# Stages of a four-layer transformer kernel that begin with batches 0 to 3 inside the stage ahead

**Trace summary.** How to read it: one execution, slowest core, us unless ns; L and a number is a source line. 1 busy time by engine, 2 the same in 40 slices (tenths; PEclk the granted TensorE clock), 3 DMA queues, 4 the chain that set the end, 5 groups by cost and what they waited for, 6 DMA issues and landing times. The chain is left out here.

```text
span 1351.2 us, 22274 instructions
## 1 busy us (share of the span) xinstructions
PE 1086.0 (80%) x8547; PEld 839.1 (62%) x8547; DVE 844.4 (62%) x1959; ACT 605.4 (45%) x1204; POOL 248.3 (18%) x346
## 2 busy tenths in 40 slices
PE   6267776989998677879989988997679951867998
PEld 4234454568983465769867766775358840545997
DVE  4889985864255568542377757787666667864222
ACT  1178883755437447434344434443012213742443
POOL 2264533830001235110000000002310030111000
PEclk9688988999999779979999999999779985986999
DMA  7000000021000000200110000003000000000000
GB/s 237 19 1 1 1 1 1 2 82 44 1 1 1 1 2 1 95 0 1 53 54 1 1 1 0 1 2 125 1 1 1 1 1 0 1 1 1 1 1 16
DMA packets 10953, 25.67 MB, mean 19 GB/s; under 512 B 4104, under 2 KB 8832, under 8 KB 9568
## 3 DMA queue, kind: packets, MB, share of 16 engines
q1 hardware_dynamic: 10848, 24.24, 5.1%
HBM read 23.71 MB, written 0.52 MB: 18 GB/s over the span
## 5 line engine op out<-in xcount | busy, mean ns | idle before, releaser
L1236 ACT ACTIVATE arena<-bank,w_L_ffn_b1T 128x512 f32<-128x512 f32 x192 | 129.6, 689 | 161.4 <-PE bank L1178 161.0
L1273 DVE SCALAR_TENSOR_TENSOR x<-bank,gate_c,x 128x128 f32<-128x128 f32 x192 | 54.1, 344 | 179.3 <-PE bank L1213 175.0
L263 POOL TENSOR_TENSOR norm_rstd<-norm_std,minus_half 128x4 f32<-128x4 f32 x24 | 25.1, 1046 | 645.3 <-DVE norm_std L258 645.3
L1178 PE MATMUL bank<-x_high,w_low 128*128 128x512 f32 x264 | 111.7, 423 | 18.7 <-DVE w_low L1187 17.7
L1213 PEld LDWEIGHTS bank<-bufA,arena 128*128 128x128 f32 x1024 | 120.4, 194 | 2.3
L1213 PE MATMUL bank<-bufA,arena 128*128 128x128 f32 x1024 | 121.2, 277 | 0.0
L1178 PE MATMUL bank<-x_low,w_high 128*128 128x512 f32 x264 | 105.8, 401 | 0.0
L1178 PE MATMUL bank<-x_high,w_high 128*128 128x512 f32 x264 | 105.8, 401 | 0.0
L494 ACT ACTIVATE arena<-arena 128x128 f32<-128x128 f32 x256 | 80.4, 395 | 42.8 <-DVE arena L502 42.8
L2133 ACT ACTIVATE arena<-arena 128x512 f32<-128x512 f32 x64 | 40.3, 630 | 122.9 <-DVE arena L2182 122.9
L1178 PEld LDWEIGHTS bank<-x_high,w_low 128*128 128x128 f32 x264 | 51.5, 195 | 28.5 <-DVE w_low L1187 12.6
(11 more groups left out here) (437 smaller groups left out, 2452.7 us busy)
## 6 DMA issues: line engine op xcount, KB each, us to landing
bufA<-in_L_ffn_w SPq DMA_DIRECT2D x4, 2048.0 KB, 10.2
bufB<-in_L_ffn_W SPq DMA_DIRECT2D x2, 2048.0 KB, 10.2
bufB<-in_L_ffn_Wgu SPq DMA_DIRECT2D x1, 2304.0 KB, 8.5
bufA<-in_L_attn_Wqkv SPq DMA_DIRECT2D x1, 2048.0 KB, 7.8
bufB<-in_L_ffn_Wd SPq DMA_DIRECT2D x1, 1152.0 KB, 10.8
arena<-in_L_attn_Wout SPq DMA_DIRECT2D x1, 1024.0 KB, 9.9
x<-in_x SPq DMA_DIRECT2D x1, 512.0 KB, 3.6
ctxT<-in_ctxT SPq DMA_DIRECT2D x1, 512.0 KB, 4.0
```

Source lines behind the costliest of these rows:

```text
L263: pool.tensor_tensor(rstd[:, c], std[:, c], mhalf[:, c], ALU.pow).then_inc(norm[st]["rstd"].sem, 1)
L1178: m = pe.matmul(bank[:, :], a[:, ws], b[:, c], start=n == 0, stop=n == 2)
L1236: act.activation(m["h"][k % 2][:, f, :], banks[f][:, :], ACT.Gelu, bias=b1[:, c:c + 1]).then_inc(g["hidden"].sem, 1)
L1273: dve.scalar_tensor_tensor(x_blk(4 * t + j), banks[4 + n % 4][:, j * P:(j + 1) * P], gc[:, 4 * t + j, u:u + 1], x_blk(4 * t + j), ALU.mult ...
```

**Old kernel.**

| what | value |
|---|---|
| time, median of 3 runs | 1352.45 us (1351.9 to 1352.82) |
| the profiled execution: its time, its span | 1352.87 us, 1351.2 us |
| PE (matmul) busy | 1086.0 us, 80% |
| PEld (weight load) busy | 839.1 us, 62% |
| DVE busy | 844.4 us, 62% |
| ACT busy | 605.4 us, 45% |
| POOL busy | 248.3 us, 18% |
| mean granted TensorE clock | 0.903 |

**Computes.**

```python
x = x + _L2_attn_ref(_layernorm(x), W_qkv, W_out)         # 32 heads, ALiBi, causal softmax
x = x + _L2_xattn_ref(_layernorm(x), ctx_1024, ctx_1024, ...)  # linear attention, elu(q) + 1, cumulated sums
x = x + _L2_ffn_ref(_layernorm(x), ...)                   # shared expert + top 2 of 8, silu gate, 256 hidden
x = x + _L3_attn_ref(_layernorm(x), ...)                  # attention of 3 to 10 chosen queries per head
x = x + _L3_xattn_ref(_layernorm(x), ctx_1024, W, b)      # part1 = x1 @ W1.T ; part2 = mean of x2 @ W2.T
x = x + _L3_ffn_ref(_layernorm(x), ...)                   # top 1 of 8 experts, gelu, 512 hidden
...
bias = ALIBI_SLOPES[:, None, None] * rel[None, :, :]      # in _L2_attn_ref
scores = jnp.einsum('bhqd,bhkd->bhqk', q, k) / math.sqrt(HEAD_DIM) + bias[None]
```

**Change tried.** From `L2_xattn` to `L3_ffn` each stage now takes statistics, centres, transposes and first products of batches 0 to 3 in the loop of the stage before (functions named `..._ahead_...`), and of batches 4 to 7 after that stage's end. The projections of `L2_xattn` and `L3_attn` are made by halves, in other banks of PSUM, and more of their results leave PSUM through ScalarE. The units of `L2_ffn` go in pairs of experts, so that its last two units are both of batches 4 to 7. Buffers change places: the matrices of `L2_ffn` go to `bufA` and those of `L3_ffn` to `bufB`. The biases are made by ScalarE, four heads in each of eight units of layer 1's experts. The result is stored in two halves.

```diff
+        def biases_act(act, g):
+
+            if g == 0:
+                act.wait_ge(*rel_ready(1))
+                act.wait_ge(*weights("L2_attn"))
+            for h in range(4 * g, 4 * g + 4):
+                o = act.activation(bias[:, h, :], rel, ACT.Copy, scale=W["slopes"][:, h:h + 1])
+            o.then_inc(biases.sem, 1)
...
-            pool.tensor_tensor(rel, rel, causal[:, :], ALU.add).then_inc(*pool_step.next())
-            pool.wait_ge(*pool_step.now())
-            pool.wait_ge(*weights("L2_attn"))
-            pool.tensor_tensor(bias, bc(rel, 1, QH), bc(W["slopes"][:, :], 2, P), ALU.mult).then_inc(biases.sem, 1)
+            pool.tensor_tensor(rel, rel, causal[:, :], ALU.add).then_inc(rel_ready.sem, 1)
...
+            if 4 <= k < 12:
+                biases_act(act, k - 4)
...
+        def layer2_cross_ahead_pe(pe, step):
+            if step == UNITS + 1:
+                pe.wait_ge(*weights("L2_xattn"))
+                pe.wait_ge(*b2g["masked"](2 * UNITS))
+                turn_x_pe(pe, "L2_xattn", 0, 0)
+                project_tokens_half_pe(pe, c2m, 1, W["L2_xattn_Wv"][:, :], ctxT, 0)
+                project_tokens_half_pe(pe, c2m, 4, W["L2_xattn_Wv"][:, :], ctxT, 1)
+            if step == UNITS + 3:
+                for h in range(2):
+                    pe.wait_ge(*b2g["probs"](2 * UNITS - 1 + h))
+                    project_half_pe(pe, c2m, 2 + h, W["L2_xattn_Wk"][:, :], ctxT, h)
+            if step == UNITS + 4:
+                pe.wait_ge(*norm["L2_xattn"]["xn0"](1))
+                project_half_pe(pe, c2m, 0, W["L2_xattn_Wq"][:, :], xnT, 0)
+
+        def layer2_cross_ahead_act(act, step):
+            if step == UNITS + 2:
+                keep_xnT(act, "A", "L2_xattn", 0, 0)
+            if step == UNITS + 4:
+                act.wait_ge(*weights("L2_xattn"))
+                keys_out_act(act, 0)
+                keys_out_act(act, 1)
+
+        def layer2_cross_ahead_dve(dve, step):
+            if step == 4:
+                stats_dve(dve, "L2_xattn", 0)
+            if step == 6:
+                centre_dve(dve, "L2_xattn", 0)
+            if step == UNITS + 3:
+                for h in range(2):
+                    result_out(dve, "V", c2m, h, C2_BANKS[h], c2["v"][:, h * BANK:(h + 1) * BANK], W["L2_xattn_bv"][:, :])
...
+                if u == 0:
+                    turn_x_pe(pe, "L2_xattn", 1, 5)
+                if u == 1:
+                    pe.wait_ge(*norm["L2_xattn"]["xn1"](1))
+                    project_half_pe(pe, c2m, 5, W["L2_xattn_Wq"][:, :], xnT, 1)
+                layer2_experts_ahead_pe(pe, u)
...
+            elu_low_dve(dve, 0)
+            elu_low_dve(dve, 1)
+            stats_dve(dve, "L2_xattn", 1)
+            elu_dve(dve, 0)
+            elu_dve(dve, 1)
             dve.wait_ge(*g["elu"](2))
             mask_batch_keys(dve, c2["qM"][0], c2["qT"], 0).then_inc(g["km_dve"].sem, 1)
-            dve.wait_ge(*g["x_biased"](2))
+            centre_dve(dve, "L2_xattn", 1)
...
+        E2_UNITS = ([(2 * p + e, t) for p in range(3) for t in range(2) for e in range(2)] + [(6, 0), (6, 1)]
+                    + [(7 + e, t) for t in range(2) for e in range(2)])
...
+        def layer2_experts_ahead_pe(pe, u):
+            if u == 7:
+                pe.wait_ge(*c2g["masked"](4 * NB))
+                turn_x_pe(pe, "L2_ffn", 0, 3)
+            if u == 8:
+                experts2_up_pe(pe, 0)
+            if u == 9:
+                pe.wait_ge(*c2g["weighed"](8))
+                experts2_up_pe(pe, 1)
+                pe.wait_ge(*xs["L2_xattn"](7))
+                experts2_down_pe(pe, 0)
+
+        def layer2_experts_ahead_act(act, u):
+            if u == 7:
+                keep_xnT(act, "A", "L2_ffn", 0, 3)
+            if u >= 8:
+                experts2_silu_act(act, u - 8)
+
+        def layer2_experts_ahead_dve(dve, u):
+            if u == 5:
+                stats_dve(dve, "L2_ffn", 0)
+            if u == 6:
+                centre_dve(dve, "L2_ffn", 0)
+            if u == 7:
+                dve.wait_ge(*in_A(96))
+                experts2_weights_dve(dve, 0)
+                split_tokens_dve(dve, "L2_ffn", e2g, 0)
+                experts2_weights_dve(dve, 1)
+            if u == 8:
+                experts2_hidden_dve(dve, 0)
...
+            turn_x_pe(pe, "L2_ffn", 1, 7)
             xnT_ready(pe, "L2_ffn")
             pe.wait_ge(*weights("L2_ffn"))
-            token_logits_pe(pe, g, W["L2_ffn_WrT"][:, :], NE, xnT)
-            pe.wait_ge(*in_B(64))
-            for step in range(1, 20):
-                k = step - 1
+            token_logits_pe(pe, e2g, W["L2_ffn_WrT"][:, :], NE, xnT)
+            for k in range(2, 19):
                 if k < 18:
-                    u, t = divmod(k, 2)
-                    pe.wait_ge(*g["w_split"](u + 1))
-                    if k < 2:
-                        pe.wait_ge(*g["x_split"](k + 1))
-                    for n in range(4):
-                        i = 4 * k + n
-                        if i >= 6:
-
-                            pe.wait_ge(*g["silu" if i % 2 == 0 else "hidden"]((i - 6) // 2 + 1))
-                        up_product(pe, banks[i % 6], u % 2, t, (0, 2, 1, 3)[n]).then_inc(g["up_made"].sem, 1)
-                k = step - 2
-                if k >= 0:
-                    u, t = divmod(k, 2)
-                    pe.wait_ge(*g["hidden"](2 * k + 2))
-                    if k >= 2:
-                        pe.wait_ge(*xs["L2_ffn"](4 * (k - 2) + 4))
-                    elif k == 1:
-                        pe.wait_ge(*g["gate_low"](1))
-                    for j in range(4):
-                        for f in range(2):
-                            o = pe.matmul(banks[6 + k % 2][:, j * P:(j + 1) * P], e2["h"][k % 2][:, f, j * P:(j + 1) * P],
-                                          e2_down[:, u * FI + f * P:u * FI + (f + 1) * P], start=f == 0, stop=f == 1)
-                    o.then_inc(g["down_made"].sem, 1)
+                    experts2_up_pe(pe, k)
+                experts2_down_pe(pe, k - 1)
+                layer3_attention_ahead_pe(pe, k)
...
+        def layer3_attention_ahead_pe(pe, k):
+            if k == 17:
+                pe.wait_ge(*e2g["silu"](34))
+                turn_x_pe(pe, "L3_attn", 0, 0)
+            if k == 18:
+                pe.wait_ge(*weights("L3_attn"))
+                pe.wait_ge(*norm["L3_attn"]["xn0"](1))
+                for n in range(4):
+                    a3_result_pe(pe, 0, n)
+
+        def layer3_attention_ahead_act(act, k):
+            if k == 17:
+                keep_xnT(act, "A", "L3_attn", 0, 0)
+
+        def layer3_attention_ahead_dve(dve, k):
+            if k == 9:
+                layer3_context_dve(dve)
+            if k == 16:
+                stats_dve(dve, "L3_attn", 0)
+                centre_dve(dve, "L3_attn", 0)
...
+            turn_x_pe(pe, "L3_attn", 1, 5)
+            pe.wait_ge(*norm["L3_attn"]["xn1"](1))
+            for n in range(4):
+                if n >= 2:
+                    pe.wait_ge(*a3m.out(n - 2))
+                a3_result_pe(pe, 1, n)
...
+        def layer3_cross_ahead_pe(pe, u, point):
+            if (u, point) == (7, "end"):
+                pe.wait_ge(*a3s["lowered"](3 * NB))
+                pe.wait_ge(*a3s["exped"](4 * NB - 3))
+                turn_x_pe(pe, "L3_xattn", 0, 3)
+            if (u, point) == (8, "end"):
+                pe.wait_ge(*weights("L3_xattn"))
+                mix_pe(pe, 0, 2)
+
+        def layer3_cross_ahead_act(act, u):
+            if u == 7:
+                keep_xnT(act, "A", "L3_xattn", 0, 3)
+
+        def layer3_cross_ahead_pool(pool, u):
+            if u == 5:
+                rstd_pool(pool, "L3_xattn", 0)
+                add_bias_pool(pool, "L3_xattn", W["L3_xattn_b"][:, :], c3_biased, 0)
+
+        def layer3_cross_ahead_dve(dve, u):
+            if u == 5:
+                stats_dve(dve, "L3_xattn", 0)
+            if u == 6:
+                centre_dve(dve, "L3_xattn", 0)
+            if u == 7:
+                dve.wait_ge(*in_B(64))
+                experts_weights_dve(dve, m3g, m3_w1, 0)
+                experts_weights_dve(dve, m3g, m3_w1, 1)
+            if u == 8:
+                mix_add_dve(dve, 0, 2)
+                stats_dve(dve, "L3_ffn", 0)
+
+        def layer3_cross_pe(pe):
+            turn_x_pe(pe, "L3_ffn", 0, 1)
+            turn_x_pe(pe, "L3_xattn", 1, 6)
+            experts_up_pe(pe, m3g, 0)
+            pe.wait_ge(*norm["L3_ffn"]["xn0"](1))
+            mix_pe(pe, 1, 5)
+            experts_up_pe(pe, m3g, 1)
+            experts_down_pe(pe, m3g, m3, m3_w2, "L3_ffn", 0)
+
+        def layer3_cross_act(act):
+            keep_xnT(act, "A", "L3_ffn", 0, 1)
+            keep_xnT(act, "A", "L3_xattn", 1, 6)
...
+        def layer3_cross_dve(dve):
+            stats_dve(dve, "L3_xattn", 1)
+            centre_dve(dve, "L3_ffn", 0)
+            centre_dve(dve, "L3_xattn", 1)
+            split_tokens_dve(dve, "L3_ffn", m3g, 0)
```

(145 more changed lines are left out.)

305 lines of the change are left out of this document (163 added, 142 removed).

**Forecast.** Expert stages with TensorE running without pause and the seams between stages, where it mostly waits, were taken to set the end. Seam gains less the loop's cost, 3 + 9 + 5 + 18 - 2 = 33 us, gave 1319 us, between 1308 and 1332.

**Outcome.** Faster: a run takes 1.8% less time than it did.

| | before | after |
|---|---|---|
| median time, us | 1352.63 (1351.9 to 1353.19) | 1328.78 (1326.14 to 1330.57) |
| ratio, 95% interval | | 0.9822 (0.9803 to 0.9841) |
| span of the profiled execution, us | 1351.2 | 1326.0 |
| PE / DVE / ACT / POOL busy, us | 1086.0 / 844.4 / 605.4 / 248.3 | 1081.3 / 831.4 / 623.6 / 240.8 |

The kernel is 23.9 us faster, 1.8%; 33 us were predicted. Where faster is taken to mean by at least 2%, this counts as the same, which had a chance of 0.02; the 0.94 on faster was too sure. The engines' busy time hardly moved.

What follows compares the result with a forecast made beforehand.

Steps and rivals of the forecast that it cites:

- The biases were off the path and stay off it: Making of the biases: claimed to be off the path before and after the change, with no gain in the sum.
- The seam from layer 2's attention to the cross attention, 3 us won: From the copy ending layer 2's attention to the keys' ELU, 12.4 us before: 3 us taken as won.
- The seam into layer 2's experts, 9 us won: From the cross attention's last x to the third unit of up products, 22.0 us before: 9 us taken as won.
- The seam into layer 3's projections, 5 us won: From statistics behind layer 2's experts to the last projection's first eviction, 16.3 us before: about 11 remain, 5 won.
- The seam over layer 3's cross attention into its experts, 18 us won: From layer 3 attention's last output product to the fourth unit of up products, 52.2 us before: 34 remain, 18 won.
- The attention's loop gives back 2 us: Attention loop ahead of the seam over layer 3's cross attention: claimed to give back 2 us of the gain.
- The way in which the prediction thought the kernel might end slower: Four loops ahead of seams each lose 9 to 10 us, 38 together, against 35 won: 1355 us; chance of slower 0.04.

**Why the prediction came out 10 us too low.**

The main cause of the measured gain is as predicted: the stages' early start at the seams. With the seams alone, and the biases as before, the kernel was 1.6% faster (1332.5 against 1354.2 us). Behind layers 0 and 1 the change won 29.7 us where 33 us were forecast, but that nearness is partly luck: three errors in the terms nearly cancelled. Most of the rest of the miss, 4.5 us in the two traces, lies in layers 0 and 1.

- *"The biases were off the path and stay off it."* Wrong. GpSimd's single 128 x 4096 product held up a 128 x 64 product of the gate on VectorE, which took 7.11 us in place of 0.22 us; the additions to x, the next weights and TensorE waited behind it. With the change of the biases alone the kernel took 1345.2 us, 7.2 us less. The prediction gave the biases no price and showed no row for them; the wait was in the trace of before, where TensorE stood for 11.63 us (4.74 us with the change).
- *The seam from layer 2's attention to the cross attention, 3 us won.* Up to the first masked scores 8.3 us were won (17.9 to 9.6 us). The cross attention's loop, now with the second half's norm and early experts in it, gave 8.0 us back (41.5 to 49.5 us), and layer 2's attention took 3.0 us longer. Together this is a loss of 2.7 us.
- *The seam into layer 2's experts, 9 us won.* 7.9 us won from the last x on, with part of the loop's loss belonging to it: with this seam's early work placed behind the loop, the loop got 4.35 us shorter and the experts 10.95 us longer, so starting early was worth 6.6 us. At the experts' own end VectorE's centring for the next stage stood ahead of the last hidden product. With it behind, experts and projections took 79.4 us; with it ahead, 82.9 us in three traces and 80.4 us in two others, so it hid between 0.9 and 3.5 us.
- *The seam into layer 3's projections, 5 us won.* 5.6 us. Right.
- *The seam over layer 3's cross attention into its experts, 18 us won.* 20.2 us by the end of the kernel, with the store in two halves in it. About right in size. With the early work taken out of the loop ahead and put behind it, loop and seam together changed by no more than traces of the same code differ (203.1 us, against 200.6 to 204.0 us), so the gain does not come from the work placed in the loop, but from how the stages behind it are ordered. That it is the experts' products covering the second half's norm was argued from the timeline and not tried by itself. Part of it is TensorE's clock, which the prediction did not name: granted 0.88 before and 0.95 after, with the same 16 router products in 3.55 and 1.95 us.
- *The attention's loop gives back 2 us.* This is the term that failed: it gave back 8.25 us in layer 3 alone. Of that, 4.6 us were one wait: GpSimd's addition of a bias waited for VectorE's centring of the round after, and the masking of the next keys stood behind it. With this addition moved by one round, the round fell from 11.9 to 7.3 us and the kernel to 1320.0 us (3.8 us of that gain lie behind the layers that spread).
- *Spread.* Layers 0 and 1, whose work did not change, reached the same point at 556.4 us in the trace after and at 552.0 us in that of before; the traces of the experiments fell between 553.3 and 554.4 us. TensorE's busy time up to there was 3.9 us longer in the trace after, at a granted clock of 0.88 against 0.89. Why the clock differed stays open.

In sum: the loops ahead of the seams gave back about 19 us (3.0, 8.0 and 8.25) where 2 us were named and a few more were netted into the seams' terms; the seams won 42 us (8.3, 7.9, 5.6, 20.2) where the net terms said 35, and the biases 6.9 us that were not in the sum. The way in which the prediction thought the kernel might end slower, loops that lose 38 us to the inserted work, thus came about by half. The projections by halves, the results that leave PSUM through ScalarE, the pairs of experts and the split store were not tried one by one.

**What to carry to other kernels.**

Work that is moved into a loop ahead costs what its place in each engine's order costs, not its busy time: look which wait stands ahead of the next thing that the slowest chain needs, and put the instruction that waits for another engine behind it. What is won at a seam has to be read together with the loop ahead of it; in one of the two loops tested here the overlap paid 6.6 us, in the other nothing above the spread as long as one instruction in it cost 4.6 us. Before an instruction is called off the path because its engine is idle, look for an instruction of another engine that starts with it and lasts as long.

**What the runs showed of the hardware.**

- A 7 us GpSimd `tensor_tensor` between SBUF tiles stopped VectorE's two-input products on SBUF (7.11 us and, in another run, 6.44 us, against 0.22 us alone), while in that other run a reduction and a reciprocal with one input ran in 0.22 and 0.20 us beside it, and a two-input product that began together with the GpSimd instruction in 0.23 us. The Trainium skill, "SBUF — State Buffer", section "Who interferes with whom", says that a VectorE instruction with two SBUF inputs contends with a GpSimd instruction that reads SBUF, that one with at most one input (outside the 2-port modes) does not, and that contention for the port pair that the two engines share is an exclusive lock. The trace agrees: the product that was held up ended within 0.1 us of GpSimd's instruction in both runs.
- GpSimd ran its instructions in their order: masking that needed nothing new stood behind an addition that waited 5.66 us. The Trainium skill, "PSUM — Partial Sum Buffer", section "Engine vs sequencer instructions", calls the queues of ScalarE, VectorE and GpSimd strict FIFO; the trace agrees.
- Four centring instructions (128 x 128) took 2.49 us on VectorE while GpSimd ran four memsets (1.92 us in all) beside them, and 1.11 us elsewhere in the same kernel. In two other runs the same four took 1.66 us while the memsets took 2.20 us.
- With the centring ahead of the last hidden product, where it took 2.49 us (three traces) TensorE's last down products waited longer (the last group of 16 began 4.94 to 4.96 us after the one before, against 4.10 us) and the granted clock in the projections behind was 0.85; where it took 1.66 us (two traces), it was 1.00.
